# Two small weights multiplied whole, in plain fp32, instead of split in two parts, with the list of steps laid anew

## What was changed

`k_ip1` and `v_ip1` are no longer staged and split. Each comes whole, in one transfer, into a buffer of its own (`w_whole`), as do the image tokens (`ip_in`), and the two products are plain fp32 of 4 matmuls each. The casts and subtractions of these two weights and of the tokens go, and with them the waits of the transfers that shared memory with them. The split buffers shrink from 8 to 6 weights. The list of steps has another order for all engines; the kinds of work in it are otherwise the same, and the fills at its end have the same counts.

```diff
-PLACE = {"k_text0": 0, "k_ip0": 1, "k_text1": 2, "v_ip0": 3, "v_text0": 4, "v_text1": 5, "k_ip1": 6, "v_ip1": 7}
+PLACE = {"k_text0": 0, "k_ip0": 1, "k_text1": 2, "v_ip0": 3, "v_text0": 4, "v_text1": 5}
+
+WHOLE = ("k_ip1", "v_ip1")
...
-0.mT.0.0 ... 0.weight.6 0.begin.v.1.1 ... 0.exp.0.1.1 0.weight.7 0.wo.0 0.pv.0.0 0.exp.0.1.2 0.exp.0.2.0 0.ipk.1 0.exp.0.2.1
+0.v.1.0 0.max.0.13 0.v.1.1 0.ones.0 0.load.0 0.exp.0.0.0 ... 0.exp.0.2.0 0.ipk.1 0.exp.0.2.1 0.wo.0 0.exp.0.2.2 0.load.1
...
-        w_hi = sb("w_hi", [P, KD, len(WEIGHTS) * C], F32R)
-        w_lo = sb("w_lo", [P, KD, len(WEIGHTS) * C], F32R)
+        w_hi = sb("w_hi", [P, KD, len(PLACE) * C], F32R)
+        w_lo = sb("w_lo", [P, KD, len(PLACE) * C], F32R)
+        w_whole = sb("w_whole", [P, len(WHOLE), KD, C])
+        ip_in = sb("ip_in", [P, KD, B * IP1])
...
         def stack_q(queue, b, lay, j):
             queue.wait_ge(q_hi_done[lay], 2 * (b + 1))
-            if b == 0 and lay == 1:
-                queue.wait_ge(*freed(0, "ipv", 1))
...
-                    sp.wait_ge(*split_done(len(WEIGHTS) - 1))
+                    sp.wait_ge(*split_done(len(PLACE) - 1))
                     for lay in range(2):
                         sp.dma_start(wo[:, lay], Wo[lay]).then_inc(wo_loaded[lay], 16)
...
-                elif kind == "load" and step[1] < len(LOADS):
-                    load_weight(step[1])
+                elif kind == "load":
+                    w = step[1]
+                    sp.dma_start(w_whole[:, w], weights[WHOLE[w]]).then_inc(whole_loaded[w], 16)
...
-                elif kind == "ip":
-                    act.wait_ge(ip_loaded, 16)
-                    copy(ip_hi, ip_in).then_inc(ip_hi_done, 1)
...
-                elif kind == "ip":
-                    dve.wait_ge(ip_hi_done, 1)
-                    nc.vector.tensor_tensor(ip_lo, ip_in, f32(ip_hi), ALU.subtract).then_inc(ip_lo_done, 1)
...
             def image_tokens(b, step, name):
-                weight_split(0, name)
-                pe.wait_ge(ip_lo_done, 1)
+                w = WHOLE.index(name)
+                pe.wait_ge(whole_loaded[w], 16)
+                pe.wait_ge(ip_loaded, 16)
                 t = claim(b, *step)
-                a = slice(0, C)
-                product(t[0:IPN, 0:C], [term for k in range(KD) for term in parts(
-                    ip_hi[:, k, :], ip_lo[:, k, :], weight(w_hi, name, k, a), weight(w_lo, name, k, a))])\
+                product(t[0:IPN, 0:C], [(ip_in[:, k, :], w_whole[:, w, k, :]) for k in range(KD)])\
                     .then_inc(full(b, *step), 1)
```

More of the change, by code:

```diff
@@ L43 @@
 WEIGHTS = ["k_text0", "k_ip0", "k_text1", "v_ip0", "v_text0", "v_text1", "k_ip1", "v_ip1"]
-PLACE = {"k_text0": 0, "k_ip0": 1, "k_text1": 2, "v_ip0": 3, "v_text0": 4, "v_text1": 5, "k_ip1": 6, "v_ip1": 7}
+PLACE = {"k_text0": 0, "k_ip0": 1, "k_text1": 2, "v_ip0": 3, "v_text0": 4, "v_text1": 5}
+WHOLE = ("k_ip1", "v_ip1")
 ORDER = """
-0.warm.0 0.ctx.0.0 0.weight.0 0.qs.0.0 0.ctx.0.1 0.ks.0.0 0.ks.0.1 0.ctx.0.2 0.weight.1 0.ks.0.3 0.weight.2 0.kt.0 0.gram.0 0.k.0.0 0.k.0.1 0.qs.0.2
-0.weight.3 0.q.0 0.k.0.2 0.masks.0 0.qs.0.1 0.weight.4 0.v.0.0 0.tp.0 0.mask.1 0.tpn.0 0.v.0.1 0.begin.v.0.2 0.tpT.0 0.max.0.0 0.max.0.1 0.qs.0.3
@@ L54 @@
[L54 to L89, removed]
@@ L90 @@
-3.pv.1.2 3.exp.1.4.0 3.exp.1.4.1 3.exp.1.4.2 2.hsT.1 3.pv.1.3 3.qs.1.1 3.pv.1.4 3.oT.1.0 3.oT.1.1 3.oT.1.2 2.out.1 3.hsT.1 2.store.1 3.out.1 3.store.1
-2.fill.7.324 3.qs.1.3
+0.ctx.0.0 0.weight.0 0.ks.0.0 0.qs.0.0 0.ctx.0.1 0.ctx.0.2 0.warm.0 0.weight.1 0.ks.0.1 0.kt.0 0.weight.2 0.gram.0 0.qs.0.1 0.k.0.0 0.k.0.1 0.weight.3
+0.q.0 0.k.0.2 0.weight.4 0.v.0.0 0.qs.0.2 0.tp.0 0.v.0.1 0.tpT.0 0.tpn.0 0.masks.0 0.weight.5 0.begin.v.0.2 0.v.0.2 0.mask.1 0.qs.0.3 0.sem.0
+0.max.0.0 0.max.0.1 0.max.0.8 0.begin.v.0.3 0.semT.0 0.max.0.9 0.v.0.3 0.max.0.2 0.max.0.3 0.begin.k.1.0 0.max.0.10 0.begin.k.1.1 0.max.0.11 0.max.0.4
@@ new lines @@
+0.max.0.5 0.k.1.0 0.max.0.6 0.max.0.7 0.max.0.16 0.k.1.1 0.begin.v.1.1 0.mT.0.0 0.max.0.17 0.ks.0.2 0.max.0.18 0.begin.v.1.0 0.max.0.19 0.max.0.12
+0.v.1.0 0.max.0.13 0.v.1.1 0.ones.0 0.load.0 0.exp.0.0.0 0.ks.0.3 0.exp.0.0.1 0.max.0.14 0.exp.0.0.2 0.max.0.15 1.next 0.v.1.2 0.exp.0.1.0 0.exp.0.1.1
+0.pv.0.0 0.mT.0.1 0.exp.0.1.2 0.exp.0.2.0 0.ipk.1 0.exp.0.2.1 0.wo.0 0.exp.0.2.2 0.load.1 0.aux.1 0.pv.0.1 0.exp.0.3.0 0.exp.0.3.1 0.exp.0.3.2
+0.pv.0.2 0.exp.0.4.0 0.wq.1 0.exp.0.4.1 0.exp.0.4.2 0.pv.0.3 1.ctx.0.0 0.ipkT.1 0.ks.1.2 0.pv.0.4 0.ks.1.0 0.masked 0.residual.0 0.aux.0 0.oT.0.0
@@ new lines @@
+0.ks.1.1 1.ctx.0.1 0.oT.0.1 1.kt.0 0.oT.0.2 0.extra 0.ipv.1 0.ks.1.3 1.qs.0.0 1.ctx.0.2 0.hsT.0 0.kip 1.v.0.0 0.out.0 1.q.0 0.xT.1 0.qs.1.3 1.k.0.0
+0.q.1 1.k.0.1 1.k.0.2 1.v.0.1 1.tp.0 0.max.1.0 1.tpn.0 1.begin.v.0.2 0.max.1.8 1.gram.0 0.max.1.2 1.qs.0.2 1.v.0.2 0.qs.1.0 0.max.1.10 1.tpT.0
+0.max.1.4 1.begin.v.0.3 0.qs.1.2 0.max.1.6 1.v.0.3 0.max.1.16 1.sem.0 0.max.1.18 0.mT.1.0 1.begin.k.1.0 0.max.1.12 0.max.1.14 1.k.1.0 1.begin.k.1.1
+1.qs.0.1 0.exp.1.0.0 0.mT.1.1 1.max.0.0 1.max.0.1 1.k.1.1 0.exp.1.0.1 1.max.0.8 1.max.0.9 1.max.0.2 0.exp.1.0.2 0.exp.1.1.0 0.exp.1.1.1 0.exp.1.1.2
@@ new lines @@
+1.max.0.3 0.pv.1.0 1.max.0.10 0.exp.1.2.0 1.max.0.11 1.max.0.4 0.exp.1.2.1 0.exp.1.2.2 1.max.0.5 0.pv.1.1 1.max.0.6 1.qs.0.3 1.max.0.7 0.exp.1.3.0
+1.max.0.16 0.pv.1.2 1.mT.0.0 1.max.0.17 0.exp.1.3.1 0.exp.1.3.2 1.max.0.18 1.semT.0 1.ks.1.2 1.ks.1.3 1.max.0.19 1.max.0.12 0.exp.1.4.0 0.qs.1.1
+0.exp.1.4.1 1.max.0.13 1.extra 0.exp.1.4.2 1.ks.0.3 1.max.0.14 1.ks.0.0 0.pv.1.3 1.max.0.15 1.ks.0.2 1.exp.0.0.0 1.exp.0.0.1 1.exp.0.0.2 0.pv.1.4
+1.mT.0.1 0.oT.1.0 1.exp.0.1.0 1.exp.0.1.1 1.ks.0.1 1.v.1.0 1.exp.0.1.2 0.oT.1.1 0.oT.1.2 1.exp.0.2.0 1.ks.1.1 1.exp.0.2.1 2.next 1.exp.0.2.2 1.pv.0.0
@@ new lines @@
+1.pv.0.1 1.begin.v.1.1 1.exp.0.3.0 1.v.1.1 0.hsT.1 1.masked 1.exp.0.3.1 1.exp.0.3.2 1.exp.0.4.0 1.pv.0.2 1.exp.0.4.1 1.exp.0.4.2 0.store.1 0.out.1
+1.pv.0.3 1.pv.0.4 1.residual.0 1.oT.0.0 1.oT.0.1 1.kip 1.oT.0.2 2.q.0 1.hsT.0 1.v.1.2 1.ks.1.0 2.ctx.0.0 2.ctx.0.1 1.out.0 2.ctx.0.2 2.qs.0.3 2.qs.0.1
+2.kt.0 1.xT.1 2.k.0.0 1.q.1 1.qs.1.1 2.k.0.1 2.k.0.2 2.v.0.0 2.qs.0.0 2.ks.0.1 1.qs.1.3 2.tp.0 1.max.1.0 1.qs.1.0 1.max.1.8 2.gram.0 2.tpn.0 1.max.1.2
+1.max.1.10 2.tpT.0 2.begin.v.0.1 1.max.1.4 2.sem.0 1.max.1.6 2.v.0.1 1.max.1.16 1.qs.1.2 2.begin.v.0.2 1.max.1.18 1.mT.1.0 2.v.0.2 1.max.1.12
@@ new lines @@
+1.max.1.14 2.begin.k.1.1 2.begin.k.1.0 1.mT.1.1 2.max.0.0 2.max.0.1 2.k.1.0 2.max.0.8 2.k.1.1 2.semT.0 2.ks.0.2 2.max.0.9 2.max.0.2 1.exp.1.0.0
+2.max.0.3 2.ks.0.3 2.begin.v.0.3 1.exp.1.0.1 2.v.0.3 2.max.0.10 1.exp.1.0.2 2.max.0.11 2.max.0.4 1.exp.1.1.0 1.exp.1.1.1 2.max.0.5 2.qs.0.2 1.pv.1.0
+2.max.0.6 1.exp.1.1.2 1.exp.1.2.0 3.next 1.exp.1.2.1 2.max.0.7 2.max.0.16 1.pv.1.1 2.mT.0.0 2.max.0.17 1.exp.1.2.2 1.exp.1.3.0 2.ks.0.0 1.exp.1.3.1
+2.max.0.18 2.max.0.19 1.pv.1.2 1.exp.1.3.2 2.max.0.12 1.exp.1.4.0 2.max.0.13 2.max.0.14 1.exp.1.4.1 1.exp.1.4.2 2.max.0.15 1.pv.1.3 2.ks.1.0 2.masked
@@ new lines @@
+1.pv.1.4 2.mT.0.1 2.exp.0.0.0 2.exp.0.0.1 1.oT.1.0 2.exp.0.0.2 2.ks.1.2 1.oT.1.1 2.ks.1.1 2.v.1.0 2.exp.0.1.0 3.qs.0.0 2.exp.0.1.1 2.exp.0.1.2
+1.oT.1.2 2.begin.v.1.1 2.exp.0.2.0 2.exp.0.2.1 2.pv.0.0 2.pv.0.1 2.exp.0.2.2 2.exp.0.3.0 2.v.1.1 1.hsT.1 2.exp.0.3.1 2.exp.0.3.2 2.ks.1.3 2.exp.0.4.0
+2.pv.0.2 2.exp.0.4.1 2.exp.0.4.2 2.kip 2.extra 2.qs.1.1 1.out.1 2.pv.0.3 2.pv.0.4 2.oT.0.0 1.store.1 2.oT.0.1 2.v.1.2 2.oT.0.2 2.residual.0 3.ctx.0.0
+3.ctx.0.1 3.q.0 3.qs.0.1 2.hsT.0 3.kt.0 2.out.0 2.xT.1 3.ctx.0.2 2.fill.2.304 2.q.1 3.k.0.0 3.k.0.1 3.k.0.2 2.max.1.0 2.qs.1.0 2.max.1.8 3.gram.0
@@ new lines @@
+2.qs.1.3 2.max.1.2 3.ks.0.0 2.max.1.10 3.tp.0 2.max.1.4 2.qs.1.2 3.tpn.0 2.max.1.6 3.v.0.0 2.max.1.16 2.max.1.18 2.mT.1.0 3.tpT.0 3.begin.v.0.1
+2.max.1.12 3.sem.0 3.ks.0.2 2.max.1.14 3.v.0.1 3.semT.0 3.qs.0.2 2.mT.1.1 3.max.0.0 3.max.0.1 3.max.0.8 3.begin.k.1.0 3.max.0.9 3.max.0.2 3.max.0.3
+3.k.1.0 3.max.0.10 3.max.0.11 3.begin.k.1.1 3.max.0.4 3.max.0.5 3.ks.0.1 3.begin.v.0.2 3.max.0.6 3.max.0.7 3.k.1.1 3.max.0.16 3.qs.0.3 3.max.0.17
+3.mT.0.0 3.v.0.2 3.ks.0.3 3.begin.v.0.3 3.max.0.18 3.max.0.19 3.max.0.12 3.v.0.3 3.exp.0.0.0 3.max.0.13 3.max.0.14 3.max.0.15 3.exp.0.0.1 3.kip
@@ new lines @@
+3.exp.0.0.2 2.fill.10.90 3.mT.0.1 3.exp.0.1.0 3.masked 3.exp.0.1.1 3.exp.0.1.2 3.pv.0.0 3.extra 3.exp.0.2.0 3.exp.0.2.1 3.exp.0.2.2 3.residual.0
+3.pv.0.1 3.exp.0.3.0 3.exp.0.3.1 3.exp.0.3.2 3.pv.0.2 3.exp.0.4.0 3.exp.0.4.1 3.exp.0.4.2 3.pv.0.3 2.fill.1.303 3.pv.0.4 3.oT.0.0 3.oT.0.1 2.exp.1.0.0
+2.fill.1.305 3.oT.0.2 3.ks.1.2 3.begin.v.1.0 3.ks.1.1 2.exp.1.0.1 3.ks.1.0 2.exp.1.0.2 3.hsT.0 2.exp.1.1.0 3.out.0 2.fill.1.313 3.qs.1.0 3.xT.1
+2.exp.1.1.1 3.qs.1.2 3.q.1 2.pv.1.0 3.v.1.0 2.exp.1.1.2 2.exp.1.2.0 3.begin.v.1.1 3.v.1.1 2.exp.1.2.1 3.v.1.2 3.max.1.0 3.ks.1.3 3.max.1.8 2.pv.1.1
@@ new lines @@
+3.max.1.2 2.exp.1.2.2 3.max.1.10 2.exp.1.3.0 3.max.1.4 2.exp.1.3.1 3.max.1.6 2.exp.1.3.2 2.pv.1.2 3.mT.1.0 3.qs.1.1 2.exp.1.4.0 3.max.1.16 2.exp.1.4.1
```

(17 more changed lines are left out.)

## What the kernel has to compute

```python
text, ip_h = encoder_hidden_states[:, :-12], encoder_hidden_states[:, -12:]
q = _split_heads(hidden_states @ w_q, 20)
k_ip = _split_heads(ip_h @ w_k_ip, HEADS)      # (12 tokens x 512) @ (512 x 320)
v_ip = _split_heads(ip_h @ w_v_ip, HEADS)
out_ip = _merge_heads(_sdpa(q, k_ip, v_ip, mask=mask_ip))
out = (out_text + out_ip) @ w_out + b_out + residual
```

## Where the time went without the edit

| what | value |
|---|---|
| median time of 3 executions | 290.36 us (290.29 to 290.69) |
| the profiled execution's own time | 290.2 us |
| its span on the slowest core | 288.4 us (the eight cores: 285.6 to 288.4) |
| granted TensorE clock, all cores | 1.0 |
| TensorE busy (matmul) | 275.2 us, 95% |
| TensorE weight load busy | 244.0 us, 85% |
| VectorE / ScalarE / GpSimd busy | 185.5 / 137.7 / 60.6 us |
| chain that ended last | PE 78%, ACT 7%, DMA 7%, DVE 5% |

### Profiler output for the unedited kernel

The page is one execution under the profiler, slowest core; times in us unless marked ns, Lnnn a source line. Parts: engine busy times, 40 slices in busy tenths (PEclk is TensorE's granted clock), DMA queues, the critical chain, the costliest instruction groups (busy, mean ns, idle before and its releaser), DMA issues.

```text
span 288.4 us, 7296 instructions; the slowest of 8 cores (285.6 to 288.4 us)
## 1 busy us (share of the span) xinstructions
PE 275.2 (95%) x2858; PEld 244.0 (85%) x2858; DVE 185.5 (64%) x573; ACT 137.7 (48%) x311; POOL 60.6 (21%) x109
## 2 busy tenths in 40 slices
PE   7898898999999999999999999999999998889997
PEld 4697788778999889899999989898999977677875
DVE  2847488672448897854397868662689884118733
ACT  1545525862422676834323767652131385426650
POOL 0904644400166000000490000002470001040000
DMA  6995862458666106536571115213780003650001
GB/s 169 292 270 157 219 121 55 172 166 212 144 162 163 44 11 181 130 76 178 133 177 49 43 33 133 69 45 88 162 191 3 2 4 85 128 135 3 4 2 40
DMA packets 22052, 32.10 MB, mean 111 GB/s; under 512 B 5596, under 2 KB 17338, under 8 KB 22011
## 3 DMA queue, kind: packets, MB, share of 16 engines
q1 hardware_dynamic: 17442, 22.66, 29.5%
q0 software_dynamic: 3552, 7.83, 12.5%
q10 hardware_dynamic: 1024, 1.15, 1.4%
HBM read 11.93 MB, written 0.57 MB: 43 GB/s over the span
## 4 chain that ended last, share of the span: by engine, by line
PE 78%; ACT 7%; DMA 7%; DVE 5%; issue 2%; POOL 0%; SPq 0%; DVEq 0%; ACTq 0%; POOLq 0%
PE ring_banks L1016 41%; PE outputs_pair L1169 10%; PE ring_banks L1130 8%; PE ring_banks L1146 8%; PE ring_banks L1026 6%; DMA prob<-in_w_v_ip_dram 4%; ACT prob L609 3%; DMA prob<-in_w_k_text_dram 3%; PE outputs_pair L1130 2%; PE ring_banks L1278 2%; DVE prob L819 1%; DVE k_lo L772 1%; PE ring_banks L1260 1%; ACT w_hi L538 1%; DMA q_st<-q_lo 1%
## 5 line engine op out<-in xcount | busy, mean ns | idle before, releaser
L1016 PE MATMUL ring_banks<-w_hi,ctx_hi 128*125 128x320 f32 (+1 forms) x128 | 41.8, 326 | 2.7 <-DVE w_lo L724 1.3
L1146 PE MATMUL ring_banks<-q_st,k_st 103*125 103x224 f32 x240 | 40.7, 286 | 0.3 <-DVE k_lo L772 0.2
L1130 PE MATMUL ring_banks<-k_st,q_st 96*112 96x376 f32 (+1 forms) x130 | 37.5, 357 | 2.3 <-issue 1.5
L1016 PE MATMUL ring_banks<-w_lo,ctx_hi 128*125 128x320 f32 (+1 forms) x128 | 39.6, 309 | 0.0
L1016 PE MATMUL ring_banks<-w_hi,ctx_lo 128*125 128x320 f32 (+1 forms) x128 | 39.5, 309 | 0.0
L1169 PE MATMUL outputs_pair<-prob,val 125*17 125x112 f32 x1280 | 37.3, 260 | 1.3 <-ACT prob L609 1.0
L819 DVE TENSOR_TENSOR prob<-ring_banks,semT 125x448 f32<-125x448 f32 x60 | 34.1, 617 | 6.5 <-PE ring_banks L1146 5.9
L1146 PEld LDWEIGHTS ring_banks<-q_st,k_st 103*125 103x125 f32 x240 | 33.9, 188 | 4.7 <-issue 3.1
L609 ACT ACTIVATE prob<-prob 125x448 f32<-125x448 f32 x60 | 32.5, 578 | 10.7 <-DVE prob L819 10.6
L807 DVE CUSTOM_DVE_ANT_0 ring_banks<-ring_banks,sem_f 112x298 f32<-112x298 f32 x80 | 37.3, 466 | 0.0
L615 ACT ACTIVATE prob<-ring_banks 125x448 f32<-125x448 f32 x60 | 29.7, 545 | 13.0 <-PE ring_banks L1146 9.9
(11 more groups left out here) (145 smaller groups left out, 481.8 us busy)
## 6 DMA issues: line engine op xcount, KB each, us to landing
ctx_in<-in_ctxT_dram SPq DMA_DIRECT2D x4, 752.0 KB, 5.8
k_st<-k_hi POOLq DMA_DIRECT2D x16, 141.0 KB, 2.8
k_st<-k_hi SPq DMA_DIRECT2D x16, 141.0 KB, 3.1
q_st<-q_hi SPq DMA_DIRECT2D x24, 84.0 KB, 2.7
k_st<-k_hi POOLq DMA_DIRECT2D x16, 94.0 KB, 3.0
k_st<-k_hi SPq DMA_DIRECT2D x16, 94.0 KB, 2.7
q_st<-q_hi SPq DMA_DIRECT2D x24, 56.0 KB, 2.1
wq<-in_Wq_dram SPq DMA_DIRECT2D x2, 576.0 KB, 9.4
```

The lines of the kernel that those rows point to most:

```text
L1016: last = nc.tensor.matmul(dst, *terms[t], start=(t == 0), stop=(t == n - 1))
L1130: last = nc.tensor.matmul(t[0:S, 0:TP], q_st[place][0:rows, p, r * S:r * S + S], k_st[place][0:rows, p, :], start=True, stop=True)
L1146: last = nc.tensor.matmul(t[0:CT, r * PAIR_W:r * PAIR_W + PAIR_W], k_st[place][0:K_EXP, p, c * CT:c * CT + CT], q_st[place][0:K_EXP, p, :] ...
```

## On the chip

Change in run time: -0.43%.

The kernel after takes 289.52 us (median of 22 executions) beside 290.71 us for the kernel before in the same sessions. The ratio is 0.9957, with a 95% interval of 0.9943 to 0.9971: 0.43% faster, 1.2 us. Medians here are over all executions, ratios leave out the few in which a die ran slower at a lower granted clock.

What follows compares the result with a forecast made beforehand. The prediction took TensorE to bound the kernel: 290.36 us, plus 1.4 us for the fp32 products, minus 1.5 us regained in gaps, gave about 290.2 us, range 288.4 to 291.9 us.

Steps and rivals of the forecast that it cites:

- TensorE bounds the kernel, and what is added to it counts unless a gap takes it up: From 50 us to the last batch TensorE has hardly a gap, so added work counts in full unless a gap absorbs it.
- The fp32 products cost 1.4 us more: The two image-token products: 2.45 us each as plain fp32 against 1.75 us as twelve passes, +1.4 us together.
- ScalarE's freed casts give back 0.9 us in the gaps between 50 and 70 us: Four removed ScalarE casts, two on the chain with 1.25 us, give back some 0.9 us, bounded by TensorE's gaps.
- The first 40 us keep their products, and 40 to 50 us give 0.6 us: Transfers and products unchanged before 40 us; from 40 to 50 us the list regains 0.6 of 1.22 us of gaps.
- The new list changes nothing at the end: At the kernel's end only the order of waits changes; put at zero, with most of the uncertainty.
- The terms: Whole kernel: 290.36 us before, +1.4 us for fp32 products, -1.5 us regained in gaps, about 290.2 us.
- the range: Whole kernel's time after the change: 288.4 to 291.9 us.
- the middle: Whole kernel's predicted time after the change: 290.2 us.
- 1.5 us given: Gain credited between 40 and 70 us: some 0.9 us plus 0.6 us, -1.5 us.
- The most likely side: Whole kernel faster by over 0.2%, chance 0.40; within 0.2% had 0.23, slower by over 0.2% had 0.37.

Runs made afterwards that it cites:

- after mending: Split weights in the new list, but constant rows ahead of GpSimd's subtractions, and half loads, splits and first weight's product later: 297.31 us, ratio 1.0238.

## Review

### Why the prediction was right, and where it wasn't

The main cause of the measured gain, 1.2 us of 290.7 us (ratio 0.9957, 0.9943 to 0.9971), is the new list of steps in the first 50 us, laid over weights that need no splitting there. Together they take TensorE's idle time between 20 and 50 us from 2.7 to 0.7 us (mean of eight cores); the weights alone, in the old list, took it to 1.9 us. The image tokens' first product starts 2.7 us sooner after the first queries, of which the weights alone gave 0.9 us. That arithmetic alone left the time where it was, 290.7 us, ratio 0.9990 (0.9961 to 1.0018), because its two fp32 products cost 1.0 us. With the same arithmetic, the new list up to the second batch's first output projection, near 127 us, and the old order behind it, the kernel took 289.0 us, ratio 0.9934 (0.9909 to 0.9959). With the box masks and one stacking order put back where they had been, the rest of the change as it is, the time was 290.3 us (ratio 0.9989, 0.9961 to 1.0017), and the tokens' first product came 0.65 us later than in the full change.

Step by step:

- *TensorE bounds the kernel, and what is added to it counts unless a gap takes it up.* Right. TensorE got 1.0 us more to do and the kernel got faster only because 2 us of gaps closed.
- *The fp32 products cost 1.4 us more.* Right in mechanism, too large. From the first start of a product to the start of what follows it, they take 2.27 us each instead of 1.75 us, +1.0 us. The forecast set starts against ends: its 1.75 us are from start to start, and the 1.84 us of the output projection's six records run to the end of the last, which overlaps the next work. Their starts are 0.27 us apart, as those of the new products are, and not 0.307 us.
- *ScalarE's freed casts give back 0.9 us in the gaps between 50 and 70 us.* This step failed. On the slowest cores ScalarE's busy time fell from 9.23 to 7.91 us between 50 and 60 us, but TensorE's stayed at 9.4 us. The stretch from the tokens' first product to the output projection became 0.96 us longer, with 1.0 us of added work in it, so some 0.1 us came back there. It was 16.74 to 16.76 us in every kernel with whole weights, whatever its list. What the freed engines gave back came earlier: with the arithmetic changed alone, 0.9 us ahead of the first product, in part by a wait for VectorE's probabilities that shrank from 0.80 to 0.16 us on core 0.
- *The first 40 us keep their products, and 40 to 50 us give 0.6 us.* This is the step that missed most. Between 20 and 40 us the idle time fell from 1.6 to 0.5 us and between 40 and 50 us from 1.1 to 0.2 us; with the arithmetic changed alone it was 1.3 and 0.6 us. The profile of the kernel before showed those gaps, and the diff showed that masks, key stacking and the first maxima had changed places there; they were passed over because the transfers of that stretch stayed.
- *The new list changes nothing at the end.* Wrong by 0.75 us, in the direction of a loss. In the third batch the transpose of x now follows its output projection directly and waits 0.7 us for VectorE. In the kernel with the old order from the second batch's first output projection on, that stretch was 54.18 us again instead of 54.87 us.

The terms add up to 290.26 us, written as 290.2 us, so the forecast lay 0.1 to 0.16 us under the time before, and the measured gain was 1.2 us. That the range held owes little to luck: without the loss in the last batch the kernel took 289.0 us, still inside it. That the middle came within 0.7 us of the measured time does owe to luck, as 2.7 us won early against 1.5 us given and 0.75 us lost late against nothing had opposite signs. The most likely side was right, with 0.40; the margin was far too small.

What the moves do together isn't the sum of what each does. With the masks behind the last values and the queries' second group stacked first, in the otherwise old list, nothing was gained (ratio 1.0014, 0.9989 to 1.0039): TensorE came to the first head's maximum before the stacked keys had landed and stood 1.5 to 1.9 us, and on two of the eight cores the granted clock then fell to about half, which cost them some 2 us more. The full change has the remaining values and the semantic product ahead of that maximum; that this is what fills the gap was read from the lists and the trace, and wasn't tried by itself.

The new order and the unsplit weights also need each other more than was foreseen, at least in the two layouts tried. With split weights in the new list the kernel took 307.4 us, and 297.3 us after mending. In the first, half loads beside the keys' stacking slowed a 94 KB transfer from 2.1 to 7.1 us, and constant rows queued behind subtractions held TensorE up for 7.7 to 9.9 us, with a granted clock of 0.50 behind it. In the second, the load that waits for a staging area held back the transposed maxima, for which TensorE then stood 3.1 to 4.9 us. Whole weights have buffers of their own, so their loads wait for no staging area. Whether a third layout with split weights would keep the gain stays open.

### What to carry to other kernels

When a diff lays the order of steps anew, list the bottleneck engine's gaps before the change with what ended each, and ask of each whether the new order puts other work there; here the gaps decided more than the arithmetic did. Closing a gap brings the engine sooner to the next thing it needs, so check that this has landed by then: two moves without the third only moved the wait. When two costs are compared, take both from start to start, up to the start of what follows; a last record's overlapping end made 1.0 us look like 1.4 us. And on a kernel whose cores differ by more than the effect, compare the same landmarks over all cores and stretch by stretch, and learn each stretch's scatter from kernels that are alike in it: here it was below 0.1 us in some stretches and 0.56 us in another.

### What the runs showed of the hardware that was not expected

- A plain fp32 matmul of 320 columns with 32 stationary columns shows as two records whose starts are 0.27 us apart, so 0.54 us, against 0.146 us for a fp32r pass. Four such matmuls took 2.27 us until the next work began and the twelve passes of the three-term split 1.75 us, so the split is only a quarter cheaper on TensorE.
- A 94 KB stacking transfer landed in 2.1 us with no load from memory beside it, and in 4.3 to 7.1 us, on three cores looked at, beside two loads of 320 KB that another engine had issued at nearly the same time. A 3.5 KB transfer issued behind loads of 320, 752 and 168 KB took 5.1 us.
- While TensorE stood for 9.9 us its granted clock fell to 0.50 (1.2 GHz), and it was back at 1.00 only after more than 5 us of work. After waits of only 1.7 us it fell to 0.50 and 0.58, averaged over the 2 us behind, on two cores of one kernel, while a core that had waited 1.9 us stayed at 1.00. All eight cores of the kernel after ran at 1.00 throughout its profiled execution.
